# Another order of the jobs on a shared PSUM bank in a fused attention and FFN kernel

**Trace summary.** One profiled execution on the slowest core, in us unless ns is written; L12 is line 12 of the kernel. 1 busy time (PEld: TensorE's weight loads), 2 busy tenths in 40 slices (PEclk: granted clock), 3 DMA queues, 4 the chain that ended last, 5 costly groups with the idle time before them and its releaser, 6 DMA issues.

```text
span 523.1 us, 16697 instructions
## 1 busy us (share of the span) xinstructions
PE 401.8 (77%) x6431; PEld 318.1 (61%) x6431; DVE 339.5 (65%) x936; ACT 373.3 (71%) x733; POOL 318.0 (61%) x400
## 2 busy tenths in 40 slices
PE   3315777969787878797987878888787888888982
PEld 1103555857666666676766666677666766776771
DVE  6797587874866467766566467765868665756541
ACT  2214897976787877878586877868787868886850
POOL 5474455673766757685556658765767566675344
PEclk9999999998999999999798999989999989998996
DMA  6586564367434343457434253376634434343200
GB/s 181 137 149 146 136 185 137 99 190 190 118 108 122 113 134 106 150 154 180 124 108 114 86 148 107 94 218 165 149 109 128 127 112 129 121 118 102 63 13 15
DMA packets 93194, 66.51 MB, mean 127 GB/s; under 512 B 4988, under 2 KB 92862, under 8 KB 93118
## 3 DMA queue, kind: packets, MB, share of 16 engines
q1 hardware_dynamic: 93118, 65.47, 45.8%
HBM read 42.25 MB, written 23.21 MB: 125 GB/s over the span
## 4 chain that ended last, share of the span: by engine, by line
PE 49%; DVE 14%; DMA 11%; issue 11%; POOL 6%; ACT 6%; SPq 2%; DVEq 0%; POOLq 0%; ACTq 0%
PE p_t L1100 12%; PE p_pv L1202 11%; PE p_s L1174 8%; DMA d_skew<-d_rows 6%; PE p_rv L1225 4%; PE p_m L1100 4%; DVE t_b L958 3%; PE p_m L1263 3%; PE p_m L1276 3%; DMA win<-d_skew 2%; DVE t_b L964 2%; PE p_r L1161 2%; ACT lrow L708 2%; DVE lrow L934 2%; ACT pT L716 2%
## 5 line engine op out<-in xcount | busy, mean ns | idle before, releaser
L934 DVE CUSTOM_DVE_ANT_1 lrow<-p_s,win 128x512 f32<-128x512 f32 x240 | 164.8, 687 | 151.2 <-PE p_s L1174 144.4
L708 ACT ACTIVATE lrow<-lrow,mins 128x512 f32<-128x512 f32 x256 | 187.1, 731 | 1.2 <-DVE mins L934 1.2
L716 ACT ACTIVATE pT<-p_t 128x512 f32<-128x512 f32 x256 | 154.1, 603 | 30.3 <-PE p_t L1100 30.3
L1100 PE MATMUL p_t<-ident,lrow 128*128 128x128 f32 x1024 | 159.8, 279 | 13.5 <-ACT pT L716 13.3
L1100 PEld LDWEIGHTS p_t<-ident,lrow 128*128 128x128 f32 x1024 | 121.7, 144 | 26.0 <-ACT lrow L708 13.0
L1174 PE MATMUL p_s<-k_st,q_st 96*128 96x128 bf16 (+1 forms) x640 | 102.2, 259 | 5.6 <-DMA k_st<-d_parts 4.5
L576 POOL TENSOR_TENSOR d_rows<-d_rows,steps 128x512 f32<-128x512 f32 x64 | 85.8, 1340 | 5.0
L1202 PE MATMUL p_pv<-pT,vv 128*9 128x128 f32 x2048 | 82.9, 281 | 0.0
L573 POOL TENSOR_TENSOR steps<-band,d_rows 128x512 f32<-128x512 f32 x64 | 68.0, 1062 | 9.5 <-ACT d_rows L724 9.4
L1174 PEld LDWEIGHTS p_s<-k_st,q_st 96*128 96x128 bf16 x640 | 49.1, 100 | 17.2 <-DMA k_st<-d_parts 4.8
L1202 PEld LDWEIGHTS p_pv<-pT,vv 128*9 128x9 f32 x2048 | 44.0, 91 | 23.2 <-issue 22.5
(11 more groups left out here) (145 smaller groups left out, 620.5 us busy)
## 6 DMA issues: line engine op xcount, KB each, us to landing
d_skew<-d_rows SPq DMA_DIRECT2D x64, 256.0 KB, 3.2
win<-d_skew SPq DMA_DIRECT2D x32, 512.0 KB, 3.9
win<-d_skew SPq DMA_DIRECT2D x32, 384.0 KB, 3.5
d_parts<-qk_parts SPq DMA_DIRECT2D x12, 224.0 KB, 3.5
k_st<-d_parts SPq DMA_DIRECT2D x8, 336.0 KB
k_st<-d_parts SPq DMA_DIRECT2D x8, 224.0 KB
d_parts<-qk_parts SPq DMA_DIRECT2D x12, 128.0 KB, 2.9
q_st<-d_parts SPq DMA_DIRECT2D x16, 96.0 KB
```

The costliest lines, as they stand in the source:

```text
L708: act.activation(lrow[:, n % LRING, :], lrow[:, n % LRING, :], ACT.Exp, bias=mins[:, n % 8:n % 8 + 1], scale=-1.0).then_inc(a_p, 1)
L716: act.activation(pT[:, n % PRING, :, :].rearrange("p a b -> p (a b)"), p_t[n % 2][:, :], ACT.Copy)\
L934: dve.tensor_tensor_reduce(halves[0], halves[1], rel, -1.0, BIG, ALU.add, ALU.min, mins[:, n % 8:n % 8 + 1]).then_inc(v_l, 1)
L1100: return pe.transpose(dst, src, ident[0:rows, 0:rows])
```

**Old kernel.**

| what | value |
|---|---|
| median of 3 runs | 520.75 us (520.37 to 522.61) |
| the profiled execution: time, span | 525.43 us, 523.1 us |
| TensorE (PE) matmul busy | 401.8 us, 77% |
| VectorE (DVE) busy | 339.5 us, 65% |
| ScalarE (ACT) busy | 373.3 us, 71% |
| GpSimd (POOL) busy | 318.0 us, 61% |
| chain that ended last | PE 49%, DVE 14%, DMA 11%, issue 11%, POOL 6%, ACT 6% |
| mean granted TensorE clock | 0.966 |

**Reference program.**

```python
xn = layernorm(x)
q, k, v = heads(xn @ Wq.T + bq), heads(xn @ Wk.T + bk), heads(xn @ Wv.T + bv)
idx = clip(j - i, -64, 64) + 64                       # relative position of key j and query i
logits = q @ k.T + einsum('bhqd,qkd->bhqk', q, embK[idx])
w = softmax(logits)
s = (w @ v + einsum('bhqk,qkd->bhqd', w, embV[idx])) merged over heads @ Wo.T + bo
h = silu(fp4(xn) @ fp4(w_gate).T) * (fp4(xn) @ fp4(w_up).T)
out = x + s * silu(fp4(h) @ fp4(w_down).T)
# fp4(x): per block of 16, scale = max(max|x| / 6, 1e-12); nearest of 0, .5, 1, 1.5, 2, 3, 4, 6 times sign and scale
```

**Change tried.** The jobs of a unit get other slots, and the operations that feed and follow them move along: VectorE's, GpSimd's and SyncE's parts of the FFN chain, the quantisation of xn (due_x), the end of a unit, and the splitting of q and k for a new batch. The loop has two slots fewer in its tail. The operations themselves stay as they were.

Jobs in the order of their slots modulo 16, with the engines that read them:

| | order |
|---|---|
| before | wo 0 (DVE), pvt 1 (DVE), xq 4 (ACT), ht 5 (ACT), gate 8 (ACT, DVE), down 9 (ACT, DVE), up 12 (DVE), at 13 (ACT) |
| after | ht 0 (ACT), down 1 (ACT, DVE), xq 4 (ACT), gate 5 (ACT, DVE), up 9 (DVE), at 12 (ACT), pvt 13 (DVE), wo 14 (DVE) |

```diff
--- before.py
+++ after.py
@@ -75,15 +75,15 @@
 
 LAG_EXP, LAG_T, LAG_EV, LAG_PV = 2, 4, 5, 10
 
-UNIT_JOBS = {"xq": 4, "gate": 8, "up": 12, "ht": 21, "down": 25, "pvt": 33, "at": 45, "wo": 48}
-
-BATCH_JOBS = {"xn": 3, "q": 6, "v": 18, "k": 22}
+UNIT_JOBS = {"xq": 4, "gate": 5, "up": 9, "ht": 16, "down": 17, "pvt": 29, "at": 44, "wo": 46}
+
+BATCH_JOBS = {"xn": 3, "q": 7, "v": 22, "k": 27}
 
 RELV_SLOTS = (22, 22, 23, 23, 26, 26, 27, 27, 30, 30, 31, 31, 34, 34, 35, 35)
 RELV_STEPS = len(RELV_SLOTS)
 RELV_END = 36
 W_SLOT = 0
-TAIL = 53
+TAIL = 51
 SLOTS = HEADS - NH + TAIL
 
 
@@ -93,15 +93,13 @@
     return u if o == 0 and 0 <= u < UNITS else None
 
 
-X_FIRST = {5: 0, 6: 1, 7: 2, 8: 2, 11: 3}
+X_FIRST = {-9: 0, -8: 1, -7: 2, 0: 2, 1: 3, 2: 3}
 
 
 def due_x(n, place):
 
-    if n == X_FIRST[place]:
-        return 0
-    u = due(n, place)
-    return u + 1 if u is not None and u + 1 < UNITS else None
+    u = 0 if n == X_FIRST[place] else due(n, place)
+    return u if u is not None and (u or n == X_FIRST[place]) else None
 
 
 def due_batch(n, offset):
@@ -468,8 +466,8 @@
                     load_window(g - 2)
                 if due_batch(n, 15):
                     write_q_parts(due_batch(n, 15))
-                if due_batch(n, 32):
-                    write_k_parts(due_batch(n, 32))
+                if due_batch(n, 36):
+                    write_k_parts(due_batch(n, 36))
                 for i in range(6):
 
                     if due_batch(n, 33 + i):
@@ -480,12 +478,12 @@
                         load_q(2 * due_batch(n, QT * NH + 1 + i) + 1, i)
                     if n == 1 + i:
                         load_q(1, i)
-                v = due(n, 44)
+                v = due(n, 42)
                 if v is not None:
                     if v:
                         sp.wait_ge(g_end, 2 * v)
                     sp.dma_start(x_end[:, :], x_u[v]).then_inc(s_xe, 16)
-                v = due(n, 52)
+                v = due(n, 50)
                 if v is not None:
                     sp.wait_ge(g_end, 2 * (v + 1))
                     sp.dma_start(out_u[v], y_end[:, :]).then_inc(s_out, 16)
@@ -596,16 +594,16 @@
                     d_rows_of(n // GRP + AHEAD - 1)
                 if n % GRP == 0 and n // GRP + 1 < GROUPS:
                     zero_edge(n // GRP + 1)
-                u = due_x(n, 6)
+                u = due_x(n, -8)
                 if u is not None:
                     quant_t(0, u, xn[:, u, :])
-                u = due_x(n, 11)
+                u = due_x(n, 2)
                 if u is not None:
                     finish_quant(0, u)
+                u = due(n, 12)
+                if u is not None:
+                    quant_t(1, u, f_g[:, :])
                 u = due(n, 15)
-                if u is not None:
-                    quant_t(1, u, f_g[:, :])
-                u = due(n, 18)
                 if u is not None:
                     finish_quant(1, u)
                 v = due(n, 38)
@@ -628,7 +626,7 @@
                         pool.wait_ge(m_full, JOB[("at", v - 1)] + 1)
                     pool.tensor_tensor(att[:, :].rearrange("p (h d) -> p h d", d=DK), pv_q[:, :, :],
                                        rinv[:, :].unsqueeze(2).to_broadcast([P, NH, DK]), ALU.mult).then_inc(g_att, 1)
-                v = due(n, 50)
+                v = due(n, 48)
                 if v is not None:
 
                     y = y_end[:, :]
@@ -999,13 +997,13 @@
                 if n < HEADS:
                     partial_rows(n)
 
-                u = due(n, 16)
+                u = due(n, 13)
                 if u is not None:
                     quant_exponent(1, u)
-                u = due(n, 17)
+                u = due(n, 14)
                 if u is not None:
                     quant_m(1, u)
-                u = due(n, 18)
+                u = due(n, 15)
                 if u is not None:
                     quant_round(1, u)
                 v = due(n, UNIT_JOBS["wo"] + 1)
@@ -1031,22 +1029,22 @@
                     if v:
                         dve.wait_ge(g_att, 5 * v)
                     dve.transpose(relT[:, :, :, :].rearrange("p h i d -> p (h i d)"), p_rv[:, :]).then_inc(v_rel, 1)
-                u = due_x(n, 5)
+                u = due_x(n, -9)
                 if u is not None:
                     quant_max(0, u, xn[:, u, :])
-                u = due_x(n, 6)
+                u = due_x(n, -8)
                 if u is not None:
                     quant_scale(0, u)
                     quant_recip(0, u)
-                u = due_x(n, 7)
+                u = due_x(n, -7)
                 if u is not None:
                     quant_exponent(0, u)
-                u = due_x(n, 8)
+                u = due_x(n, 0)
                 if u is not None:
                     if u == 0:
                         dve.wait_ge(v_round, 1)
                     quant_m(0, u)
-                u = due_x(n, 11)
+                u = due_x(n, 1)
                 if u is not None:
                     quant_round(0, u)
                 u = due(n, UNIT_JOBS["gate"] + 1)
@@ -1067,11 +1065,11 @@
                 if u is not None:
                     job_full(dve, "up", u)
                     dve.tensor_tensor(f_g[:, :], f_g[:, :], p_m[:, 0:F], ALU.mult).then_inc(m_free, 1)
-                u = due(n, 14)
+                u = due(n, 11)
                 if u is not None:
                     dve.wait_ge(m_free, JOB[("up", u)] + 1)
                     quant_max(1, u, f_g[:, :])
-                u = due(n, 15)
+                u = due(n, 12)
                 if u is not None:
                     quant_scale(1, u)
                     quant_recip(1, u)
```

**Outcome.** Run time went up by 1.2%.

The changed kernel takes 527.49 us (median of 4 runs, 526.28 to 528.91) against 521.4 us for the kernel before beside it: a ratio of 1.0117, 95% interval 1.0075 to 1.0159. It is slower by 1.2%, where about 2% faster was forecast.

What follows compares the result with a forecast made beforehand. TensorE, working its slots in order, was taken to set the time; its waits fall about 20 us, some half taken up by ScalarE and window transfers: 520.75 - 10 = about 511 us, 8 times in 10 between 497 and 524.

Steps and rivals of the forecast that it cites:

- TensorE's three waits for readers of the shared bank: TensorE waiting for Wo read (32.1 us), gate read (14.9) and up read (12.9), 59.9 us together; last two to go, 27.8 us.
- the old one: Wait of pv_sb's transposes behind the Wo read, 32.1 us in 15 units; Wo behind pvt's read was to keep about 32.
- the 20 us forecast: Net fall of TensorE's waits: 27.8 us from gate and up reads, less about 8 us of new waiting at ht.
- half of this: ScalarE, busy 71% of the span, and later window transfers take up some half of the 20 us, leaving 10 us gained.
- that place: ht one slot behind VectorE's rounding and two GpSimd operations: half a us of waiting per unit, 8 us in 16.
- the other side, 529 us: Longer Wo wait, ht over a us per unit, late windows: 2.2 us per unit against 1.7 gained; slower had chance 0.18.

**Why the prediction was wrong.**

The forecast was 511 us, by removing two of TensorE's three waits for readers of the shared bank; measured were 527.5 us.

*That the waits for the gate and up reads would go, and that the wait of Wo (the output projection) behind pvt (the transpose of the attention sums) would take the place of the old one.* Right: 27.8 us of TensorE's waits went, and of the third 27.2 us stayed where 32 had been kept in the sum. TensorE's waits on the bank fell by 22.5 us with the new wait for ht counted in, near the 20 us forecast.

*That half of this would reach the end.* This step failed. With the batch work (the projections of v and k for a new batch, the splitting of k and the writing of its parts) put back where it was, q's projection left one slot later, the new order of the unit jobs was worth nothing: 523.5 us against 523.6, a ratio of 1.0017 (0.9973 to 1.0061). The main cause of the measured outcome, by what a run gave back, is this: **the FFN's ht transpose stands one slot behind the rounding and two GpSimd steps, and its lateness is paid by ScalarE.** The prediction priced that place by TensorE's wait, 8 us (10.2 us measured). But ScalarE copies ht at the head of its slot, and the exponential and the copy of later heads stand behind that copy. GpSimd's last step ahead of ht ended 1.6 to 3.6 us after ScalarE had come to the copy, where in the kernel before it had ended earlier in all 16 units, and ScalarE's wait for ht went from 0.7 to 43.6 us. With ht and down one slot later, and nothing else, that wait was 16.0 us and the changed kernel took 520.4 us, a ratio of 0.9960 (0.9928 to 0.9992) against 1.0117: 7 to 8 us from one slot, and a sign that turns.

How a wait of ScalarE turns into time is not shown. Its waits for four jobs on the bank, ht among them, were 62.0 us before and 60.4 after, which looks as if ht had spent what the others freed. But with the batch work put back and one idle slot between pvt and Wo the kernel took 511.5 us, while ScalarE waited 46.5 us for ht and 79.7 us for the four jobs. So the price of 7 to 8 us holds for ht in this order, with TensorE's wait ahead of Wo two slots earlier; no run removed both.

*That the moved batch work needs no term.* This failed too: the prediction did not price it at all. With the batch work put back alone the change went to 523.5 us; with the batch work moved alone the kernel before went to 531.6 us, 1.7% slower. By the ratios it costs some 5 us in one order and 8 to 9 us in the other. How it does is only partly shown. In the kernel before, moved alone, SyncE came to wait 10.2 us for the last split of k and the wait for the up read grew from 12.9 to 17.1 us; in the changed kernel VectorE stood idle for 18.9 us ahead of rows, nearly all of it where a new window is due, against 6.0 us. But loading k four slots later took 6 us of those away and the time fell by 0.4%, within the noise. Which of the moved pieces (the places of v and k on the bank, VectorE's casts, GpSimd's splits) costs the rest stays open. The two parts, ht and the batch work, make 12 to 13 us of the 16.5 by which the forecast was short, if they add up, which no run tried.

*That the other side, 529 us, would come by a longer wait of Wo, by ht and by late windows.* Its number lies near the measured time, but only in part for its reasons. Wo's wait did not grow, it shrank a little. Ht made TensorE wait 0.6 us per unit, not over one, and ScalarE 2.7 us; and VectorE did come to wait where windows are due. Wo's wait matters in another way: it is what a finished separation would have been worth. The new order left pvt, which VectorE reads, directly ahead of Wo; with one idle slot between them the kernel took 511.5 us, 12 us less than with the batch work put back alone.

*The clock*, which the prediction left out, does not account for the outcome. The changed kernel spent 58 us at 1.2 GHz against 27, and TensorE's busy time rose by 17.4 us while its idle time fell. Yet with spare matmuls in the wait ahead of Wo the mean granted clock returned from 0.939 to 0.965 and the time was 526.2 us, a ratio of 1.0062 (1.0012 to 1.0112), still slower than the kernel before; and the run with ht one slot later was 7 us faster at a clock of 0.938.

**What to carry to other kernels.**

Price a tight place by the engine that reads the late job, not by the one that waits to write it: an engine that works in order holds up everything that stands behind the read, and that is where 10 us of waiting became 44. Then try the price with a run, for the wait itself is none: 46.5 us of it stood in a kernel that was 2% faster than the one before. When an order is changed so that no job follows a read directly, list the new order and look for the pair that is left; here it was pvt and Wo, and one idle slot between them was worth 12 us. Work that comes along once per batch deserves a term of its own, even where it is three jobs among hundreds.

**What the runs showed of the hardware.**

The same operation of VectorE on a 128x128 tile took several times as long when it began behind a GpSimd operation. In the kernel before, with GpSimd idle until the next step:

```profile
267.74 0.29 DVE L970 SCALAR_TENSOR_TENSOR xq<-xq,x_m 128x128 f32<-128x128 f32 x1
...
268.11 0.46 POOL L561 TENSOR_TENSOR xq<-xq,x_m 128x128 f32<-128x128 f32 x1 [2.27 <-DVE xq L970]
```

and in the changed kernel, where that step met the relative rows:

```profile
258.63 1.27 POOL L574 TENSOR_TENSOR d_rows<-d_rows,steps 128x512 f32<-128x512 f32 x1
...
258.99 1.06 DVE L968 SCALAR_TENSOR_TENSOR xq<-xq,x_m 128x128 f32<-128x128 f32 x1
```

0.29 us became 1.06, and it ended 0.15 us after GpSimd's. Over all units this operation went from 287 to 585 ns, and the exponent step of x from 567 to 1034 ns; these two add 12 us to VectorE's busy time, which rose by 11.1 us in all. In 14 of the 16 units that exponent step began within 0.1 us of a GpSimd operation's start and took 1.10 or 1.11 us, as here:

```profile
269.99 1.05 POOL L571 TENSOR_TENSOR steps<-band,d_rows 128x512 f32<-128x512 f32 x1
270.08 0.08 DVE L932 DVE_READ_ACCUMULATOR2_ANT mins<- 128x1 f32 x1
270.08 1.11 DVE L956 SCALAR_TENSOR_TENSOR x_m<-xq 128x128 uint32<-128x128 uint32 x1
```

It too ended 0.15 us after GpSimd's. The Trainium skill, SBUF — State Buffer, Terms, says that the two engines share a port pair that one of them holds for a whole instruction while the other is blocked; this trace agrees, by the 0.15 us between the two ends in both places. The change had moved VectorE's steps for x into slots where GpSimd computes relative rows.

The granted clock was at 1.2 GHz for longer though TensorE's waits on the bank were shorter: 27 us went with 59.9 us of waits for readers (32.1 of them for the Wo read, 3.3 at the longest), 58 us with 27.2 us of waits for the pvt read (2.9 at the longest) and 10.2 us for ht. What decides which wait is followed by a fall was not tried.
